# Expert-loop splitting moved a step further ahead, VectorE and GpSimd reordered within a step

## The edit

The splits run three steps ahead instead of two, and the splits of steps 3 and 4 are made before the first scan of layer 1. In a step VectorE now does its scan or C product first and the two subtractions after it. GpSimd waits for these subtractions before `bmul` or `yacc`, which are placed at other steps of a chunk. `spread_C1` moves from j = 1 to j = 2. In layer 0, TensorE's `ysum` comes before the spreads, there are two more groups of warm matmuls (2 and 8, and one group has 3 instead of 4), and ScalarE clears the first decay columns earlier.

```diff
-AHEAD = 2
+AHEAD = 3
-WARM_FIRST = [4, 4, 4]
+WARM_FIRST = [4, 4, 3, 2, 8]
@@ GpSimd, loop over the steps
-                if j < 2 and c:
-                    bmul(1, 2 * c + j)
-                elif c >= 1:
+                if s >= 2 and s + AHEAD < STEPS:
+                    pool.wait_ge(sm("lo_done"), 2 * (s + AHEAD - FIRST + 1))
+                if j == 2 and c + 1 < NPAIR:
+                    bmul(1, 2 * c + 2)
+                if j == 0 and c:
+                    bmul(1, 2 * c + 1)
+                if j == 1 and c:
                     yacc(c - 1)
@@ ScalarE
-            softplus_abs(0)
-            softplus_ln(0)
...
             act_e.wait_ge(sm("zero_ready"), 1)
             for i in range(2):
                 clear_first(DA0[i])
+            softplus_abs(0)
+            softplus_ln(0)
...
             act_e.wait_ge(sm("delta_ready1"), 1)
+            for s in range(FIRST, 2 + AHEAD):
+                split_hi(s)
             tanh_gate(0)
...
             copy_B1(0)
-            split_hi(FIRST)
@@ TensorE
             x_proj(0)
+            warm_up(WARM_FIRST[3])
...
             for k in range(DS + 2):
+                if k == 1:
+                    pe.wait_ge(sm("u_ready1"), 1)
+                    keep_warm(WARM_FIRST[4], in_bank[1][0])
+                if k >= 2:
+                    ysum(k - 2)
                 if k % 2 == 0 and k // 2 + 2 < NPAIR:
                     spread_B0(k // 2 + 2)
                 if k % 2 == 1 and k >= 3 and k // 2 + 1 < NPAIR:
                     spread_C0(k // 2 + 1)
-                if k >= 2:
-                    ysum(k - 2)
...
-                    if j == 1:
-                        spread_C1(c)
...
                     if j == 2 and c + 1 < NCH:
                         spread_comb(c + 1)
+                    if j == 2 and c:
+                        spread_C1(c)
@@ VectorE
             gate(1)
+            for s in range(FIRST, 2 + AHEAD):
+                split_lo(s)
             scan(1, 0)
-            split_lo(FIRST)
             for s in range(2, STEPS + 1):
                 c, j = divmod(s, CSTEPS)
                 if s < STEPS:
                     gate(s)
-                if s + AHEAD < STEPS:
-                    split_lo(s + AHEAD)
-                if s == STEPS:
+                if j == 0:
                     cmul1(c - 1)
                 if s == STEPS:
                     break
-                if j == 0:
-                    cmul1(c - 1)
                 if s in (9, 21):
                     weight_scale(1 + s // 21)
                 if j >= 1:
                     scan(1, 2 * c + j - 1)
+                if s + AHEAD < STEPS:
+                    split_lo(s + AHEAD)
                 if s in TERNARY:
                     ternary(*TERNARY[s])
```

More of the change, by code:

```diff
@@ L471, in _ @@
             A(ctxw[1], ctxw[1], ACT.Copy, scale=0.5).then_inc(sm("ctx1_halved"), 1)
+            act_e.wait_ge(sm("zero_ready"), 1)
+            for i in range(2):
+                clear_first(DA0[i])
             softplus_abs(0)
@@ L476, in _ @@
             A(scrap[:], Aneg[:, 0, 0, 0:1], ACT.Exp)
-            act_e.wait_ge(sm("zero_ready"), 1)
-            for i in range(2):
-                clear_first(DA0[i])
             act_e.wait_ge(sm("delta_ready0"), 1)
```

## The program it belongs to

```python
# both layers: the scan over time, u and z given
delta = softplus(dt_proj(dt_lo) + b)
state = state * exp(delta_t * A) + (delta_t * u_t) * B_t        # 16 states
y_t   = sum_n state * C_t                                       # then y + D*u, y * silu(z)
x = x + tanh(g_xattn[0]) * scan_layer0(ctx, layernorm(x))
# layer 0: experts
w = softmax(xn @ gate.T); keep the top 8 of 64, divided by their sum
x = x + tanh(g_ffn[0]) * sum_e w_e * ((silu(xn @ Wg_e) * (xn @ Wu_e)) @ Wd_e)
# layer 1
x = x + tanh(g_xattn[1]) * scan_layer1(ctx, layernorm(x))
x = x + tanh(g_ffn[1]) * ternary_network(layernorm(x))
```

## Baseline

| | |
|---|---|
| time, median of 3 | 210.71 us (210.67 to 211.54) |
| the profiled execution: its own time | 211.27 us |
| its span on the slowest core (core 2) | 209.5 us |
| spans of the eight cores | 206.1 to 209.5 us |
| mean granted TensorE clock, by core | 0.943 to 0.984 |
| busy in the span: TensorE / its weight loads | 190.2 us (91%) / 163.1 us (78%) |
| VectorE | 181.5 us (87%) |
| ScalarE / GpSimd | 119.6 us (57%) / 105.8 us (51%) |

### Its profile

How to read it: one execution, slowest core, us unless ns; L and a number is a source line. 1 busy time by engine, 2 the same in 40 slices (tenths; PEclk the granted TensorE clock), 3 DMA queues, 4 the chain that set the end, 5 groups by cost and what they waited for, 6 DMA issues and landing times.

```text
span 209.5 us, 3267 instructions; the slowest of 8 cores (206.1 to 209.5 us)
## 1 busy us (share of the span) xinstructions
PE 190.2 (91%) x1169; PEld 163.1 (78%) x1169; DVE 181.5 (87%) x282; ACT 119.6 (57%) x244; POOL 105.8 (51%) x86
## 2 busy tenths in 40 slices
PE   6899698686999949999999999999999999988894
PEld 5665475554798759999999998999999999866682
DVE  0699987997777199999999999999999999987883
ACT  4588985997231745555775474474575841743231
POOL 1032944779102553675857676666666779051300
PEclk9969669999999877999999999889999999999999
DMA  5999992000000063444544449644440000000000
GB/s 118 243 327 330 360 330 86 0 0 0 3 0 0 0 203 152 160 158 177 184 194 177 161 126 343 185 150 150 150 153 0 0 0 3 0 2 0 3 0 25
DMA packets 5361, 24.38 MB, mean 116 GB/s; under 512 B 857, under 2 KB 1242, under 8 KB 4962
## 3 DMA queue, kind: packets, MB, share of 16 engines
q1 hardware_dynamic: 5346, 24.18, 34.6%
HBM read 24.05 MB, written 0.13 MB: 115 GB/s over the span
## 4 chain that ended last, share of the span: by engine, by line
DVE 54%; PE 14%; issue 14%; POOL 7%; DMA 4%; ACT 3%; SPq 1%; POOLq 1%; DVEq 0%; ACTq 0%
DVE glo L1148 22%; DVE hs L1028 9%; PE banks L808 8%; POOL dBu L298 6%; DVE work L1132 6%; DMA pb<-in_pb 4%; DVE wq L1166 3%; DVE prod L1159 2%; PE banks L717 2%; DVE work L1133 1%; DVE stats L957 1%; PE banks L823 1%; POOL rstd L289 1%; PE banks L931 1%; ACT L613 1%
## 5 line engine op out<-in xcount | busy, mean ns | idle before, releaser
L348 POOL TENSOR_TENSOR work<-work 128x512 f32<-128x512 f32 x22 | 34.6, 1574 | 37.5 <-DVE work L1133 35.6
L298 POOL TENSOR_TENSOR dBu<-du,Bs 128x512 f32<-128x512 f32 x31 | 45.3, 1473 | 15.2 <-ACT Bs L426 13.5
L1148 DVE TENSOR_TENSOR glo<-raw,ghi 128x512 fp32r<-128x512 f32 x42 | 50.0, 1230 | 0.0
L823 PE MATMUL banks<-raw,work 128*128 128x256 f32 x192 | 46.9, 389 | 0.1
L1028 DVE TENSOR_TENSOR_SCAN hs<-banks,dBu 128x512 f32<-128x512 f32 x32 | 38.8, 1213 | 6.6 <-POOL dBu L298 4.7
L823 PEld LDWEIGHTS banks<-raw,work 128*128 128x128 f32 x192 | 35.8, 196 | 4.7 <-DVE work L1141 0.5
L808 PE MATMUL banks<-xTlo,ghi 128*128 128x256 f32 x168 | 36.4, 300 | 3.0 <-DVE glo L1148 3.0
L560 ACT ACTIVATE work<-banks 128x512 f32<-128x512 f32 x24 | 14.3, 597 | 43.1 <-PE banks L808 43.1
L808 PE MATMUL banks<-xThi,ghi 128*128 128x256 f32 x168 | 34.8, 290 | 0.0
L808 PE MATMUL banks<-xThi,glo 128*128 128x256 f32 x168 | 34.7, 289 | 0.0
L808 PEld LDWEIGHTS banks<-xTlo,ghi 128*128 128x128 f32 x168 | 27.4, 199 | 3.8 <-issue 3.4
(11 more groups left out here) (214 smaller groups left out, 251.7 us busy)
## 6 DMA issues: line engine op xcount, KB each, us to landing
raw<-in_experts SPq DMA_DIRECT2D x24, 768.0 KB, 5.5
stage<-in_wffn SPq DMA_DIRECT2D x3, 1024.0 KB, 8.9
taps<-in_taps SPq DMA_DIRECT2D x1, 512.0 KB, 6.8
pb<-in_pb SPq DMA_DIRECT2D x1, 361.5 KB, 7.6
pa<-in_pa SPq DMA_DIRECT2D x1, 306.5 KB, 3.2
pb<-in_pb SPq DMA_DIRECT2D x1, 256.0 KB, 6.4
hadw<-in_pb SPq DMA_DIRECT2D x1, 256.0 KB, 7.0
pb<-in_pb SPq DMA_DIRECT2D x1, 128.0 KB, 4.0
```

Of the source, the lines that this page charges most:

```text
L298: pool.tensor_tensor(dBu[:, n % NB], du[ly], Bs[:, m % 2, k % 2:k % 2 + 1, :].broadcast_to([P, NH, L]), ALU.mult).then_inc(sm("bmul_done"), 1)
L348: pool.tensor_tensor(av, av, combB[:, c % 2:c % 2 + 1, :].broadcast_to([P, SB, L]), ALU.mult).then_inc(sm("wmul_done"), 1)
L823: ins = pe.matmul(PS[:, DOWN, j * D:(j + 1) * D], act[:, s % 3, t], w3[:, b], start=(s == 0 and b == 0 and j == 0), stop=(s == STEPS - 1 a ...
L1148: v.tensor_tensor(glo[:, s % NSPLIT, :, g], half_of(s, g), ghi[:, s % NSPLIT, :, g].bitcast(F32), ALU.subtract).then_inc(sm("lo_done"), 1)
```

## Expected

VectorE bound the expert loop before, TensorE would after the change. Loop 4.4 us, head 3.04 plus about 1, layer 0 0.5: together 9 us, less 2.7 for the clock, leaves 6.2; predicted 204.5 us, range 201 to 208.5.

## On the chip

Faster: a run takes 4.2% less time than it did.

The changed kernel takes 201.95 us (median of 4 runs, 201.58 to 202.07) against 210.72 us before: a ratio of 0.958, 95% interval 0.955 to 0.961, so 8.8 us faster. The forecast was 204.5 us.

What follows compares the result with a forecast made beforehand.

Steps and rivals of the forecast that it cites:

- the head of the loop: Before the first split product: TensorE's idle 3.04 us should go, and about 1 us of the low clock that follows.
- the two engines hold each other off: Expert loop: VectorE's two subtractions take 2.37 us a step beside GpSimd's gating product, read as one engine holding the other off.
- one short duration and one overlap: Expert loop: shortest subtraction 0.68 us; the two subtractions' 2.37 us fall in the same stretch as GpSimd's 1.60 us gating product.
- the scan or the C product covers GpSimd's gating product: Expert loop: with this cover and GpSimd's other product waiting, VectorE's step falls to 4.0 to 4.4 us by estimate.
- TensorE becomes the bound: Expert loop: TensorE's 4.7 us step sets the pace instead of VectorE's 4.92 us.
- the scan may wait for its decay: Expert loop: the scan may wait for its decay in every third step, which fits in VectorE's slack.
- Layer 0: Layer 0: its new order and the extra warm matmuls may bring 0.5 us.
- the cost of the clock: Expert loop: 15 us near 130 us at a clock of 0.81, no longer hidden by VectorE's lag, give 2.7 us back.
- the forecast's own step of 5.4 us: Expert loop: TensorE's step would be about 5.4 us were the clock 0.81 throughout.
- the loop's term: Expert loop: 21 steps times 0.2 us, 4.4 us saved.
- the strongest way to a slower kernel: Expert loop at clock 0.81 throughout: loop 113 us instead of 108, kernel about 214 us; slower was given 0.05.

## Review

### Why the forecast was right in its mechanism and short in its size

The forecast was 204.5 us; the kernel took 201.95 us, 8.8 us less than before. The main cause: in the loop over the experts VectorE was the bound because its two subtractions a step, which read two operands from SBUF, and GpSimd's products held each other off. Alone a subtraction takes 0.68 us; beside a GpSimd product it is recorded with up to 1.79 us, and the pair took 2.37 us a step. Now it takes 1.27, 1.54 and 2.01 us in the three steps of a chunk. The new order puts the scan over GpSimd's gating product, and GpSimd's other product behind the subtractions. With all the orders of the loop put back the kernel took 206.0 us instead of 201.95, and the loop 107.85 us instead of 104.2; before the change it took 107.4 to 108.5 us. The second large cause is the head of the loop, the stretch up to the first product of split weights: with the splits of steps 3 and 4 behind the first scan again the kernel took 207.7 us.

- **That the two engines hold each other off** was forecast from one short duration and one overlap, and is shown. With the subtractions moved ahead of the scan alone the pair took 2.39 us again and the kernel 206.6 us. With only GpSimd's wait removed the engines took turns, the loop grew to 112.6 us and the kernel took 210.9 us. The scan, with one operand in PSUM, took 1.21 to 1.22 us beside GpSimd's product as without it. The Trainium skill ("SBUF — State Buffer", Who interferes with whom) states that a VectorE instruction with two SBUF inputs contends with a GpSimd instruction that reads SBUF, that the ports they share are an exclusive lock, and that a VectorE instruction with at most one SBUF input doesn't contend. The traces agree: 2.37 us for the pair of subtractions beside the product, no more than 1.22 us for the scan.
- **That the scan or the C product covers GpSimd's gating product** was right for the scan and half right for the C product: the latter lasts 0.75 of the 1.30 us, and the pair behind it takes 2.01 us. It costs nothing here, as VectorE has slack: busy 33.3 of 41 us, it needs 3.9 us a step, under the 4.0 to 4.4 us that were estimated.
- **That TensorE becomes the bound** was right: 64% of the chain that ended last is now TensorE, which is busy all of 41 us in the second half of the loop. The saving was put at 4.4 us, from a TensorE step of 4.7 us against VectorE's 4.92. The step is 4.77 us (14.31 for three), and the loop shrank by 3.3 to 4.4 us by core, by 3.6 us on the one that was slowest before.
- **That the scan may wait for its decay (ScalarE's exponential) in every third step, within slack,** was right: 0.39 us in that step, and TensorE didn't idle for it.
- **The head of the loop** was put at 4 us, 3.04 of idle time and about 1 of low clock. The timelines give 2.8 to 4.0 us. Putting these splits back cost 5.2 to 5.8 us, 3.2 as a wait; most of the rest goes with the low clock behind it (0.52 to 0.85 of full speed over 6 us on seven cores), which lengthened the loop by up to 2.6 us. In the kernel before, bound by VectorE, the clock there was as low (0.50 to 0.72 on seven cores) and the loop's length differed by 1.1 us at most between the cores.
- **Layer 0** was put at 0.5 us and is the gain that was mis-sized most: with its old order and without the extra warm matmuls the kernel took 203.9 us, 1.3 to 1.9 us more.
- **The step that failed is the cost of the clock.** The forecast took 2.7 us off the gain, since before the change the slowest core had 15 us at a clock of about 0.81 in the loop, and held that a loop bound by TensorE would show it. The changed kernel's profile has a clock of 1.00 in the loop on all eight cores, with TensorE busy without a gap. The dip was taken for what every such loop has; it was on two of the eight cores of one execution, and what set it off stays open. The term was also too large by the forecast's own step of 5.4 us at that clock: 15 us would lose 1.9 us by it, not 2.7. Without that term the same sum gives 201.8 us, which is close partly because the loop's term was too large and layer 0's too small.

The case named as the strongest way to a slower kernel, a clock of 0.81 throughout the loop, didn't occur. Its loop of 113 us equals 21 steps of 5.4 us, without the tail behind the last of them, which is 4 us in the changed kernel (104.2 less 21 times 4.77); by estimate it would have been nearer 118 us.

The parts don't add up to 8.8 us: undone one at a time, the orders of the loop (4.1), the early splits (5.8) and layer 0 (1.9) make 11.8 us. The kernel before was 0.4 to 0.6 us slower beside these runs than beside the changed kernel; with that taken off each part they make 10.2. The rest can be the low clock behind the gap: it costs 1.6 us in the median while TensorE is the bound, so it is counted in the second part, and most of it wasn't there to be saved before. This is argued from the traces; a kernel with two of the parts undone wasn't run.

### What to carry to other kernels

When an instruction's mean duration is well above its shortest, compare its start and end with the other engine's instructions: time held off counts as busy, and VectorE, busy 4.97 of 5 us, had 1.0 us of waiting in a step of 4.9 (2.37 us for two subtractions of 0.68). Give the engine that waits something with one operand in PSUM to do while the other reads SBUF, and make the other's next instruction wait for it; either half alone gained nothing in the loop here (108.1 us with the wait alone, 112.6 us with the order alone, 107.8 us before). Before charging a dip of the clock to a change, look whether all cores have it and whether it falls at the same place, and ask which bound hid it.

### What the runs showed of the hardware

- Both engines' records hold the wait. Beside a subtraction GpSimd's product is recorded with 1.6 to 1.74 us instead of 1.27, and the subtraction with up to 1.79 instead of 0.68. Where both had more to do they alternated instruction by instruction: of two subtractions in a row, the first ran, GpSimd's waiting product went in between, the second followed (the pair 2.37 us, and 2.63 us behind another GpSimd product).
- In the loop, with all eight cores at matmuls nearly without a gap, the profiled executions of the eight kernels showed the clock of about 0.81 on 2 of 64 cores, both of the kernel before. The Trainium skill ("TensorE: Matmul & The Clock Gate", Part 1) states a limit of 13/16 of the clock once three cores of a die run dense matmuls; the size agrees with this dip, but here 59 of the 64 ran from 88 to 170 us at 1.00, and the measurement decides.
- Three cores of the kernel with the subtractions ahead of the scan had a mean clock of 0.66 from 110 to 115 us and 1.00 before and after it in the loop; their loop took 108.6 to 108.8 us and that of the other five 108.1. So even in a kernel bound by VectorE such a fall went with half a microsecond; what set it off isn't shown.
- The same gap didn't bring the same clock. With the first splits late TensorE stood idle for 3.42 to 3.44 us on all eight cores ahead of the first split product. From 74 to 80 us the clock was 0.52 to 0.60 of full speed on three of them (the lower level, 1.2 GHz, is 0.5), 0.72 to 0.85 on four, and 1.00 on one. In the changed kernel, without that gap, it was 1.00 on all cores.
